# The sum of two squared planes on VectorE instead of GpSimd, in a convolution block with fractional Fourier branch

**Trace summary.** One profiled execution on the slowest core, in us unless ns is written; L12 is line 12 of the kernel. 1 busy time (PEld: TensorE's weight loads), 2 busy tenths in 40 slices (PEclk: granted clock), 3 DMA queues, 4 the chain that ended last, 5 costly groups with the idle time before them and its releaser, 6 DMA issues.

```text
span 416.3 us, 15204 instructions; the slowest of 8 cores (410.7 to 416.3 us)
## 1 busy us (share of the span) xinstructions
PE 387.6 (93%) x5864; PEld 297.4 (71%) x5864; DVE 364.7 (88%) x1068; ACT 283.2 (68%) x620; POOL 132.7 (32%) x158
## 2 busy tenths in 40 slices
PE   0499998997999999999999999999999999999994
PEld 0399998885876767665666865666777777888883
DVE  4769975966898889899999999999999999999984
ACT  1275776668787666676789678678777877878510
POOL 1142226123243313044333313343442432522410
PEclk9999998998999999999999999999999999999999
DMA  7999967679989886699899999999899999997985
GB/s 196 233 300 252 317 160 187 180 178 245 242 224 236 208 230 137 165 208 227 214 249 192 247 239 220 195 222 239 211 250 252 244 256 248 219 216 184 218 185 157
DMA packets 88013, 91.40 MB, mean 220 GB/s; under 512 B 8824, under 2 KB 74182, under 8 KB 87942
## 3 DMA queue, kind: packets, MB, share of 16 engines
q1 hardware_dynamic: 83942, 77.55, 74.3%
q0 software_dynamic: 3920, 12.85, 16.7%
q10 hardware_dynamic: 80, 0.03, 0.0%
HBM read 64.58 MB, written 25.82 MB: 217 GB/s over the span
## 4 chain that ended last, share of the span: by engine, by line
PE 76%; DVE 10%; SPq 5%; DMA 4%; issue 3%; ACT 1%; POOL 0%; DVEq 0%; ACTq 0%; POOLq 0%
PE bank L999 40%; PE bank L948 15%; PE bank L899 3%; PE bank L900 3%; PE bank L901 3%; PE bank L928 3%; SPq L568 2%; DMA arena<-in_x 2%; DMA arena<-constant_planes 1%; PE bank L873 1%; PE bank L917 1%; PE bank L957 1%; PE bank L874 1%; PE bank L875 1%; DVE arena L1823 1%
## 5 line engine op out<-in xcount | busy, mean ns | idle before, releaser
L999 PE MATMUL bank<-tb,u 96*32 96x256 f32 x3456 | 198.9, 378 | 0.5 <-DVE tb L1831 0.5
L999 PEld LDWEIGHTS bank<-tb,u 96*32 96x32 f32 x3456 | 135.3, 109 | 50.9 <-DVE tb L1831 0.9
L1451 POOL TENSOR_TENSOR arena<-arena 128x256 f32<-128x256 f32 x64 | 57.7, 901 | 149.3 <-ACT arena L1239 148.6
L948 PE MATMUL bank<-arena,cur_w 128*32 128x256 f32 x768 | 95.3, 380 | 3.4 <-DMA arena<-constant_planes 2.1
L948 PEld LDWEIGHTS bank<-arena,cur_w 128*32 128x32 f32 x768 | 47.9, 109 | 29.1 <-issue 5.3
L957 PE MATMUL bank<-arena,cur_freq 101*32 101x256 f32 x512 | 66.9, 380 | 0.0
L1294 ACT ACTIVATE dr<-arena 32x256 f32<-32x256 f32 x128 | 52.9, 413 | 15.0 <-POOL arena L1451 11.9
L1239 ACT ACTIVATE arena<-bank 128x512 f32<-128x512 f32 x64 | 38.1, 596 | 36.6 <-PE bank L957 36.4
L1285 ACT ACTIVATE dr<-bank,cur_bf 64x256 f32<-64x256 f32 x128 | 60.1, 470 | 2.4 <-DVE tb L1831 0.8
L1823 DVE TENSOR_TENSOR arena<-dr 96x384 f32<-96x384 f32 (+1 forms) x64 | 41.4, 646 | 0.0
L1426 POOL DMA_DIRECT2D arena<-in_x x44 | 37.3, 989 | 12.5 <-DVE arena L1797 6.3
(11 more groups left out here) (213 smaller groups left out, 714.5 us busy)
## 6 DMA issues: line engine op xcount, KB each, us to landing
out<-arena SPq DMA_DIRECT2D x23, 384.0 KB, 4.5
arena<-in_x POOLq DMA_DIRECT2D x22, 384.0 KB, 6.5
planes<-turn_planes SPq DMA_DIRECT2D x32, 256.0 KB, 4.2
arena<-in_x SPq DMA_DIRECT2D x32, 256.0 KB, 6.6
arena<-planes SPq DMA_DIRECT2D x32, 256.0 KB
arena<-in_x SPq DMA_DIRECT2D x124, 64.0 KB, 5.0
arena<-planes SPq DMA_DIRECT2D x62, 128.0 KB, 5.1
arena<-in_x SPq DMA_DIRECT2D x18, 384.0 KB, 6.9
```

The costliest lines, as they stand in the source:

```text
L948: last = mm(ps_c0[2 * odd * G:(2 * odd + 1) * G, 0:2 * N], cur_w0[n % 2][:, dw, odd, :], here[:, :, dw:dw + N], start=(dw == 0), stop=(dw ...
L999: last = mm(bank[j * G:(j + 1) * G, w * 2 * N:(w + 1) * 2 * N], u2[:, m, dw, third * G:(third + 1) * G], tb[:, quarter_slot(g, quarter), m ...
L1451: pool.tensor_tensor(sq[:, 0, :], sq[:, 0, :], sq[:, 1, :], ALU.add).then_inc(sum_sb, 1)
```

**Old kernel.**

- time, median of 3 runs: 418.35 us (417.61 to 419.16)
- the profiled execution: time: 418.07 us
- its span on the slowest core: 416.3 us (cores: 410.7 to 416.3)
- TensorE busy: 387.6 us, 93%
- VectorE busy: 364.7 us, 88%
- ScalarE busy: 283.2 us, 68%
- GpSimd busy: 132.7 us, 32%
- the 64 sums on GpSimd (L1451): 57.7 us, 901 ns each
- chain that ended last: PE 76%, DVE 10%, SPq 5%, DMA 4%, issue 3%, ACT 1%

**Reference program.**

```python
Fre = _frft2d(x_05, _frft_mat(H, alpha), _frft_mat(W, alpha))
Mix = jnp.concatenate([Fre.real, Fre.imag], axis=1)
Mix = _group_conv(Mix, conv05_w[None] * Y[..., None, None], conv05_b, 0)
Fre_out = jax.lax.complex(Mix[:, :C1], Mix[:, C1:])
IFRFT = jnp.abs(_frft2d(Fre_out, _frft_mat(H, -alpha), _frft_mat(W, -alpha))) / (H * W)
...
out = jnp.concatenate([x_0, IFRFT, x_1], axis=1)
out = conv3x3(out, conv2_w) + conv2_b[None, :, None, None]
return x + out
```

**Modification.** In the diff the first `step` is GpSimd's, the second VectorE's. The add of `sq[:, 0]` and `sq[:, 1]` moves from GpSimd's step to the head of VectorE's step, ahead of the folds. It waits for the squares of this step. GpSimd keeps the other work of its step, with a wait for its own earlier subtraction only.

```diff
             def step(t):
 
                 p = pair_at(t + 2)
-                pool.wait_ge(xs_sb, PAIRS + min(t - PAIR_AT + 2, PAIRS))
-                pool.wait_ge(sq_sb, done(t))
-                if t > 0:
-                    pool.wait_ge(abs_sb, before(t))
-                    pool.wait_ge(sum_sb, before(t))
-                pool.tensor_tensor(sq[:, 0, :], sq[:, 0, :], sq[:, 1, :],
-                                   ALU.add).then_inc(sum_sb, 1)
-                pool.wait_ge(sum_sb, done(t))
                 if p is not None:
+                    pool.wait_ge(xs_sb, PAIRS + p)
                     low_pair(1, p)
                 what = output_step(t - 1) if t > 0 else None
...
             def step(t):
 
                 n, s, g, k = place(t)
                 p = pair_at(t)
                 batch, e = output_at(t)
+                dve.wait_ge(sq_sb, done(t))
+                tt(sq[:, 0, :], sq[:, 0, :], sq[:, 1, :], ALU.add).then_inc(sum_sb, 1)
                 if e == 0 and batch >= 2:
                     fold_half(*image_batch(batch - 2), 2, 2)
                 if e > 0 and batch >= 1:
```

**Forecast.** With TensorE and VectorE both full, VectorE's own time and how late it lets ScalarE go on were to count. Load 21 us against collisions 22 us, about level; half of 11 us stalls plus 1 us gave +6: 424 us, range 414 to 436.

**Effect.** Run time went up by 1.7%.

The changed kernel takes 425.67 us (median of 4 runs), the kernel before 418.75 us on the same chip: a ratio of 1.0168, 95% interval 1.0135 to 1.0201, or some 7 us slower. All ratios here compare only executions in which no half of the chip ran at a visibly lower granted clock. The profile's execution took 425.96 us; the span on its slowest core is 424.1 us, as against 416.3 us.

A forecast was written before the change was run, and what follows sets the result against it.

The forecast's parts named there:

- The exchange of load for collisions: On VectorE: 64 added sums cost 21 us, the ended collisions with GpSimd's sums give back 22 us; load about level.
- What is left is latency: ScalarE's square roots can't begin until VectorE enters the step, and VectorE's window work waits for them: 1.45 us after the sum begins.
- Where the latency is paid: VectorE stalls 0.45 us in three of eight steps, 11 us, about half counted; 1 us more on TensorE through ScalarE.
- Its late lumps: ScalarE, now tied to VectorE, passes VectorE's late lumps on to TensorE: 1 us more.
- The other side, 414 us: Collisions worth 22 us, stalls hidden in VectorE's backlog, TensorE's losses before 260 us shrink: 414 us; chance of faster 0.2.

**Why the prediction was right.**

The prediction was 424 us, slower by about 6 us; measured were 425.67 us, slower by 7 us. The main cause is the order: ScalarE's square root now waits for an add that comes only when VectorE, in its own order, reaches it, and everything behind the root in ScalarE's program, the release of TensorE's banks above all, comes later. With the sum left in GpSimd and only held back until VectorE signals its step, the kernel took 1.0% more than before. The other 0.7% no run has alone; it may come from VectorE's load, which delays its steps further, and from the signal of that run, which goes out somewhat early. Point by point:

**The exchange of load for collisions comes out level: right in time, too favourable in its terms.** The prediction counted 21 us more of VectorE's time for 64 adds against 22 us given back, as GpSimd's sum and VectorE's passes no longer stretch each other. Measured in VectorE's busy time: without any sum 348.1 us, with 64 idle adds on VectorE 368.6 us, with the sum in GpSimd 364.7 us. So the adds are 20.5 us, as counted, but the collisions were 16.6 us and not 22; in the changed kernel VectorE is busy 5.8 us longer than before. In time on the chip the two do cancel: without any sum the kernel took 0.990 of the time before, and with 64 idle adds on VectorE, for which nothing waited, 1.0001. The sum in GpSimd and the load on VectorE thus cost 1.0% each.

For the collisions the Trainium skill, page "SBUF — State Buffer", section "SBUF: two separate sides", has the rule: VectorE and GpSimd share a port pair as "an exclusive lock, not a bandwidth split", and a VectorE pass with two SBUF inputs is among those that take it against a GpSimd operation that reads SBUF. This case's trace agrees: a VectorE pass on two SBUF operands went from 0.28 to 0.83 us as a GpSimd sum of 0.72 us began, while passes that read one operand from PSUM (`bank`) kept their 0.41 us under another such sum, the line of GpSimd (POOL) below:

```profile
319.21 0.41 DVE L1790 TENSOR_TENSOR arena<-bank,arena 128x256 f32<-128x256 f32 x1
319.55 0.41 DVE L1791 SCALAR_TENSOR_TENSOR arena<-bank,arena 128x256 f32<-128x256 f32 x1
```

```profile
319.22 0.73 POOL L1451 TENSOR_TENSOR arena<-arena 128x256 f32<-128x256 f32 x1 [4.31 <-ACT arena L1239]
```

**What is left is latency: right, and it is the main cause.** The prediction said that ScalarE's square roots can't begin until VectorE enters the step. ScalarE waited 38.8 us at the roots for VectorE, where it had waited 11.9 us for GpSimd. With the sum left in GpSimd, only held back until VectorE signalled its step, the kernel took 1.0104 of the time before (1.0066 to 1.0142): the order by itself makes it slower, with no load moved. And with the same number of passes on VectorE, but the root released by a signal ahead of the pass, the ratio was 1.003 where the change has 1.0168. That signal also goes out before VectorE's earlier passes are done, so this run takes away more than the add's own 0.4 us, and how the gain splits is not shown.

**Where the latency is paid: this step was mis-sized.** The prediction put about 5 us on VectorE's own stalls at the windows in short steps (0.45 us each, 24 of them, half counted) and 1 us on TensorE held up through ScalarE. It counted 1.45 us from the add's begin to the windows' first pass (L1806); in the changed kernel's stretch from 242.46 us (add) to 243.78 us (windows) it took 1.32 us. The stalls are there, 21 of them, but 18 are of 0.24 us:

```profile
349.99 0.42 DVE L1806 SCALAR_TENSOR_TENSOR arena<-dr 96x256 f32<-96x256 f32 x1 [0.24 <-ACT dr L1294]
```

All waits of VectorE at the windows come to 6.5 us, where 11 were counted before halving; in the kernel before they were 4.9 us, so that the change adds 1.6 us net. (In the kernel with 64 idle adds they were only 1.9 us; against that one it adds 4.6 us. What these stalls cost in the kernel's time no run shows.) Most of TensorE's idle time comes through ScalarE: its program is in order, so the next squares and the copy of the rows (L1285) stand behind the late root, and TensorE's next first convolution (L948) behind those. TensorE's waits on the slowest core from 125 us on, before the change and after it:

```profile
PE bank L948 <- DVE arena L1980: 0.5, 1, 0.5
PE bank L948 <- ACT arena L1230: 0.5, 1, 0.5
PE bank L999 <- DVE tb L1831: 0.5, 1, 0.5
```

```profile
PE bank L948 <- ACT dr L1285: 4.7, 6, 1.3
PE bank L948 <- issue: 3.4, 2, 2.1
```

From 140 to 380 us TensorE was idle for 1.48 us before and is for 8.13 us now on the slowest core, for 1.5 and 6.2 us as the median of the eight. The 3.4 us under "issue" are tied to no releaser by the profile and stay unexplained. The longer of the two, 2.15 us, ends at 314.82 us, and behind it the granted clock (third number from the end of each row) falls to 0.50:

```profile
312.00:314.00 2.00, 0.68 (x15) 0.16 (x4) 1.76 (x7) 1.18 (x3) 0.00 (x0) 1.00 1.16 236
316.00:318.00 2.00, 2.00 (x24) 1.21 (x20) 0.56 (x2) 0.85 (x2) 0.00 (x0) 0.50 1.07 314
```

Six of the eight cores have no such pause, and there too TensorE is idle for 5.9 to 6.5 us. That the sum of two mis-sized terms, 5 us for VectorE's stalls and 1 us for TensorE through ScalarE, came out near the measured time is partly luck.

**"Its late lumps": about the counted size, but the lesser part.** The prediction gave VectorE's uneven pieces of work as the reason for which ScalarE holds up TensorE, and 1 us for it. With the add moved ahead of the pieces at the end of a step, TensorE's idle time in the 240 us (median of the cores) fell from 6.2 to 5.5 us; the kernel took 1.0149 of the time before, which the measurement can't tell from the change's 1.0168. The other 4 us of added idle time are there without these pieces: it is mostly in the remaining work of the step that the release comes too late, and for this the prediction had no term on TensorE.

**The other side, 414 us,** asked that the end of the collisions be felt while the stalls hide in VectorE's backlog. The end of GpSimd's sum was worth 1.0%, some 4 us, just what 414 us needs; but the adds took that back (1.0001 with 64 idle adds), and the latency didn't hide.

**What to carry to other kernels.**

An operation of 0.4 us between two operations of another engine is not only a load: wherever it stands in an engine's order, the engines before and behind it are tied to that place. A lightly used engine that takes the handshake at once can be the better home even when it is slower (0.73 us against 0.41, where neither is stretched) and collides with its neighbour. Before moving such a link to a full engine, look at how long that engine's program lags behind, and at what the waiting engine has behind the wait: here it was the eviction of TensorE's next banks. And a quick test is at hand: leave the work where it is and only make it wait for the new place's turn. Here it found 1.0% of the 1.7%; its bare signal goes out early, and the new place's load is missing from it.

**What the runs showed that was not expected.**

A bare raise of a semaphore by VectorE ran ahead of its arithmetic in the two kernels whose timelines are read here. A square root that waited for it began mostly 0.96 us, once 1.57 us, before the pass behind it in VectorE's program, and a GpSimd sum that waited for it 1.13 us before, while a raise attached to the add let the root begin 0.44 us after the add's start. A test that puts a bare signal in an operation's place therefore takes away more than the operation's duration.

The collisions with GpSimd's sums were worth 16.6 us of VectorE's busy time and the adds on VectorE 20.5 us, but each side only 1.0%, some 4 us, of the kernel's. TensorE had just 1.5 us of idle time left to give back in the 240 us between 140 and 380 us. That VectorE takes up the rest in its own waits is likely (at the windows 16.7 us without any sum, 1.9 us with the idle adds) but was not shown by a run of its own.
